# Row sums gathered on VectorE, half swaps by DMA, and respread quantization in an attention and ternary-layer kernel

## The diff under test

Three parts. (1) For chunks with c > 0, VectorE adds the AB and C exponentials into `acc` as well, folds `acc` once behind C, and the RS entry is one matmul; the separate diagonal sum `accd` goes. (2) In the ring, the two half copies of each rotation move from VectorE to two DMAs that SyncE issues one entry after the unit's end, and VectorE's multiply and add run three entries after it instead of one. The start stage keeps the copies. (3) The 32 passes that sum the weight's magnitudes come every 2 entries from entry 4 (before: every 4); the 32 pieces of quantization come every 7 entries from entry 86 (before: every 5 from 26 entries behind the start of head 6). Besides, the loads behind the last Q unit are issued two entries later, and the wait for a reused buffer of exponentials is for the adds in place of the RS matmuls.

```diff
         n_ += 1
         MASK_DONE[r_] = n_
+
 ADD_DONE = {}
 FOLD_DONE = {}
-DIAG_DONE = {}
 n_ = 0
-nd_ = 0
 for r_ in range(R):
     k_, h_, c_, j_ = RING[r_]
     if k_ == "pair":
-        if j_ == 0:
-            ADD_DONE[r_] = n_ + 1
-        else:
-            n_ += 1
-            ADD_DONE[r_] = n_
-        if j_ == 2 * c_ - 1:
-            n_ += 1
-            FOLD_DONE[4 * h_ + c_] = n_
+        n_ += j_ > 0
+        ADD_DONE[r_] = n_ + (j_ == 0)
     if k_ == "AB" and c_:
-        nd_ += 1
-        DIAG_DONE[4 * h_ + c_] = nd_
+        n_ += 3
+        ADD_DONE[r_] = n_
+    if k_ == "C" and c_:
+        n_ += 1
+        ADD_DONE[r_] = n_
+        n_ += 1
+        FOLD_DONE[4 * h_ + c_] = n_
 UNITS = []
...
     for h_ in (2 * g_, 2 * g_ + 1):
         UNITS += [("K", h_, c) for c in range(CH)] + [("Q", h_, c) for c in range(CH)]
-QS_AT = NSTART + 24 * 3
+QS_AT = NSTART + 36
 UNITS.insert(QS_AT, ("QS", 0, 0))
 NPROJ = len(UNITS)
 UNITS += [("F", 0, m) for m in range(NT)]
 UNIT_OF = {u: i for i, u in enumerate(UNITS)}
 ROPES = [i for i, u in enumerate(UNITS) if u[0] in "KQ" and u[0] != "QS"]
+QSTART = sum(u < NSTART for u in ROPES)
 ROPE_OF = {u: q for q, u in enumerate(ROPES)}
...
     k_, h_, c_, j_ = RING[r_]
     if k_ != "RS" and h_ >= 2:
-        assert END_IT[UNIT_OF[("Q", h_, c_)]] <= r_ - 5 and END_IT[UNIT_OF[("K", h_, c_)]] <= r_ - 5
+        assert END_IT[UNIT_OF[("Q", h_, c_)]] <= r_ - 7 and END_IT[UNIT_OF[("K", h_, c_)]] <= r_ - 7
         assert END_IT[UNIT_OF[("V", h_ // 2, 7)]] <= r_ - 2
 IT_K = END_IT[UNIT_OF[("K", H - 1, CH - 1)]]
 IT_Q = END_IT[NPROJ - 1]
...
 NQ = 32
-QA_AT = {4 + 4 * k: k for k in range(NQ)}
-QB_AT = {FIRST_R[6] + 26 + 5 * k: k for k in range(NQ)}
-assert max(QA_AT) < FIRST_R[6] and max(QB_AT) < FIRST_R[14] - 8
+QA_AT = {4 + 2 * k: k for k in range(NQ)}
+QB_AT = {86 + 7 * k: k for k in range(NQ)}
+assert max(QA_AT) + 4 < END_IT[QS_AT] < min(QB_AT) - 2 and max(QB_AT) < FIRST_R[14] - 8
 P2_CB = [1, 1, 1, 1, 2, 2, 2, 2, 3, 3, 3, 3, 0, 0, 0, 0]
...
         aE, aI, aU, aT, aR, aN, aQ = [sem(n) for n in ("aE", "aI", "aU", "aT", "aR", "aN", "aQ")]
         aW = sem("aW")
-        vM, vA, vD, vC, vX, vR, vN = [sem(n) for n in ("vM", "vA", "vD", "vC", "vX", "vR", "vN")]
+        vM, vA, vC, vX, vR, vN = [sem(n) for n in ("vM", "vA", "vC", "vX", "vR", "vN")]
         v0s, vSt, vAg, vNb, vT, vQs, vTh, vQ, v2 = [sem(n) for n in ("v0s", "vSt", "vAg", "vNb", "vT", "vQs", "vTh", "vQ", "v2")]
         gB = sem("gB")
         dX = [sem(f"dX{i}") for i in range(4)]
         dTx = [sem(f"dTx{i}") for i in range(3)]
         dC, dC2, dTab = sem("dC"), sem("dC2"), [sem(f"dTab{i}") for i in range(CH)]
+        dHs = [sem(f"dHs{i}") for i in range(3)]
         dWk, dWq, dWv = sem("dWk"), sem("dWq"), sem("dWv")
         dSo = [sem("dSo0"), sem("dSo1")]
         dWf = [sem("dWf0"), sem("dWf1")]
...
                         rab = ring_pos("AB", h, c)
                         ab = ET[EXP_OF[rab] % NET]
                         cc = ET[EXP_OF[ring_pos("C", h, c)] % NET]
-                        e.wait_ge(vM, MASK_DONE[ring_pos("C", h, c)])
                         if c:
                             e.wait_ge(vA, FOLD_DONE[ci])
-                            e.wait_ge(vD, DIAG_DONE[ci])
-                            e.matmul(sc[:, 0:512], one[:, :], ACCF[ci % 2][:, :], start=True, stop=False)
-                            e.matmul(sc[:, 128:512], one[:, :], ACCD[ci % 2][:, :], start=False, stop=False)
-                            e.matmul(sc[:, 0:128], one[:, :], ab[:, 0:128], start=False, stop=False)
-                        else:
-                            e.matmul(sc[:, 0:512], one[:, :], ab[:, 0:512], start=True, stop=False)
-                            e.matmul(sc[:, 128:512], one[:, :], ab[:, 512:896], start=False, stop=False)
+                            e.matmul(sc[:, 0:512], one[:, :], ACCF[ci % 2][:, :], start=True, stop=True).then_inc(pS, 1)
+                            return
+                        e.wait_ge(vM, MASK_DONE[ring_pos("C", h, c)])
+                        e.matmul(sc[:, 0:512], one[:, :], ab[:, 0:512], start=True, stop=False)
+                        e.matmul(sc[:, 128:512], one[:, :], ab[:, 512:896], start=False, stop=False)
                         e.matmul(sc[:, 384:512], one[:, :], ab[:, 896:1024], start=False, stop=False)
                         e.matmul(sc[:, 256:512], one[:, :], cc[:, 0:256], start=False, stop=True).then_inc(pS, 1)
                         return
...
                         rp = RING_OF_EXP[x - NET]
                         kp, hp, cp, jp = RING[rp]
                         e.wait_ge(pP, x - NET + 1)
-                        if kp == "pair":
+                        if kp == "pair" or cp:
                             e.wait_ge(vA, ADD_DONE[rp])
                         else:
                             e.wait_ge(pS, ring_pos("RS", hp, cp) + 1)
-                            if kp == "AB" and cp:
-                                e.wait_ge(vD, DIAG_DONE[4 * hp + cp])
                     e.wait_ge(pS, r + 1)
                     n = 256 if kind == "C" else 1024
                     e.activation(out=ET[x % NET][:, 0:n], in_=sc[:, 0:n], func=AF.Exp, scale=INV_SQRT_D,
...
                     q = ROPE_OF[u]
                     rr, tt = RR[q % 3], TT[q % 2]
                     e.wait_ge(aU, u + 1)
-                    e.tensor_copy(rr[0:64, 512:1024], rr[64:128, 0:512]).then_inc(vC, 1)
-                    e.tensor_copy(rr[64:128, 512:1024], rr[0:64, 0:512]).then_inc(vC, 1)
+                    if u < NSTART:
+                        e.tensor_copy(rr[0:64, 512:1024], rr[64:128, 0:512]).then_inc(vC, 1)
+                        e.tensor_copy(rr[64:128, 512:1024], rr[0:64, 0:512]).then_inc(vC, 1)
                     if h == 0 and kind == "K":
                         e.wait_ge(dTab[c], 16)
                     if q >= 2:
                         e.wait_ge(vR, q - 1)
-                    e.wait_ge(vC, 2 * q + 2)
+                    if u < NSTART:
+                        e.wait_ge(vC, 2 * q + 2)
+                    else:
+                        e.wait_ge(dHs[q % 3], 32 * ((q - QSTART) // 3 + 1))
                     e.tensor_tensor(out=tt[:, :], in0=rr[:, :], in1=tab[:, c * 1024:(c + 1) * 1024],
                                     op=ALU.mult).then_inc(vX, 1)
                     if h >= 3 and c == 0:
...
                         if n > 1:
                             e.wait_ge(vA, n - 1)
                         e.tensor_tensor(out=acc[:, :], in0=prev[:, :], in1=et[:, :], op=ALU.add).then_inc(vA, 1)
-                        if j == 2 * c - 1:
-                            e.wait_ge(vA, n)
-                            if ci >= 2:
-                                e.wait_ge(pS, ring_pos("RS", (ci - 2) // 4, (ci - 2) % 4) + 1)
-                            e.tensor_tensor(out=ACCF[ci % 2][:, :], in0=acc[:, 0:512], in1=acc[:, 512:1024],
-                                            op=ALU.add).then_inc(vA, 1)
                     elif kind == "AB":
                         tri2 = bass.AP(tri, 0, [[128, 128], [0, 2], [1, 128]])
                         blk = bass.AP(et, 0, [[1024, 128], [512, 2], [1, 128]])
                         e.tensor_tensor(out=blk, in0=blk, in1=tri2, op=ALU.mult).then_inc(vM, 1)
                         e.tensor_tensor(out=et[:, 896:1024], in0=et[:, 896:1024], in1=tri[:, :], op=ALU.mult).then_inc(vM, 1)
                         if c:
+                            n = ADD_DONE[r]
+                            e.wait_ge(vA, n - 3)
                             e.wait_ge(vM, MASK_DONE[r])
+                            e.tensor_tensor(out=acc[:, 0:512], in0=acc[:, 0:512], in1=et[:, 0:512], op=ALU.add).then_inc(vA, 1)
+                            e.tensor_tensor(out=acc[:, 640:1024], in0=acc[:, 640:1024], in1=et[:, 512:896], op=ALU.add).then_inc(vA, 1)
+                            e.wait_ge(vA, n - 1)
+                            e.tensor_tensor(out=acc[:, 896:1024], in0=acc[:, 896:1024], in1=et[:, 896:1024], op=ALU.add).then_inc(vA, 1)
+                    elif kind == "C":
+                        e.tensor_tensor(out=et[:, 0:128], in0=et[:, 0:128], in1=tri[:, :], op=ALU.mult).then_inc(vM, 1)
+                        if c:
+                            n = ADD_DONE[r]
+                            e.wait_ge(vA, n - 1)
+                            e.wait_ge(vM, MASK_DONE[r])
+                            e.tensor_tensor(out=acc[:, 256:512], in0=acc[:, 256:512], in1=et[:, 0:256], op=ALU.add).then_inc(vA, 1)
+                            e.wait_ge(vA, n)
                             if ci >= 2:
                                 e.wait_ge(pS, ring_pos("RS", (ci - 2) // 4, (ci - 2) % 4) + 1)
-                            e.tensor_tensor(out=ACCD[ci % 2][:, :], in0=et[:, 128:512], in1=et[:, 512:896],
-                                            op=ALU.add).then_inc(vD, 1)
-                    elif kind == "C":
```

(27 more changed lines are left out.)

## The program it belongs to

```python
xn = layernorm(x)                                   # no affine part
q, k, v = (xn @ w for w in (wq, wk, wv))            # 16 heads of 128
q, k = rope(q), rope(k)     # [x1*cos - x2*sin, x1*sin + x2*cos], halves of 64
attn = softmax(causal(q @ k.T / sqrt(128)))
scale = mean(abs(weight))
w_t = clip(round(weight / (scale + 1e-10)), -1, 1) * scale
y = x + (attn @ v) @ wo + (xn @ w_t.T + bias)
```

## Where the time went without the edit

| what | value |
| --- | --- |
| time, median of 3 | 1480.93 us (1480.81 to 1481.75) |
| profiled execution, its own time | 1480.49 us |
| its span in the profile (slowest core) | 1478.9 us |
| TensorE busy | 1404.7 us (95%) |
| VectorE busy | 758.5 us (51%) |
| ScalarE busy | 579.2 us (39%) |
| chain that ended last | PE 82%, DVE 7%, DMA 6%, issue 3% |

### One profiled run, no edit

How to read it: one execution, slowest core, us unless ns; L and a number is a source line. 1 busy time by engine, 2 the same in 40 slices (tenths; PEclk the granted TensorE clock), 3 DMA queues, 4 the chain that set the end, 5 groups by cost and what they waited for, 6 DMA issues and landing times.

```text
span 1478.9 us, 24400 instructions; the slowest of 8 cores (1466.4 to 1478.9 us)
## 1 busy us (share of the span) xinstructions
PE 1404.7 (95%) x7858; PEld 758.0 (51%) x7858; DVE 758.5 (51%) x1293; ACT 579.2 (39%) x763; POOL 113.6 (8%) x96
## 2 busy tenths in 40 slices
PE   2677999999999999999999999998999999999999
PEld 1434664574574475466457447444444444444444
DVE  3556447647746746986986886874420100100121
ACT  3434466666666555555555555554410000000000
POOL 0000000000000000000000000000011121122232
PEclk9989999999999999999999999999999999999999
DMA  8885742633444225297386477228563452455254
GB/s 213 190 233 108 101 86 72 119 72 84 98 86 101 44 29 100 68 166 140 86 140 140 93 129 136 51 101 192 149 219 111 100 155 94 105 130 115 87 156 128
DMA packets 190457, 174.76 MB, mean 118 GB/s; under 512 B 89344, under 2 KB 155008, under 8 KB 188288
## 3 DMA queue, kind: packets, MB, share of 16 engines
q1 hardware_dynamic: 121744, 117.36, 30.3%
q0 software_dynamic: 57792, 33.56, 17.7%
q10 hardware_dynamic: 10800, 22.29, 4.1%
HBM read 157.45 MB, written 36.70 MB: 131 GB/s over the span
## 4 chain that ended last, share of the span: by engine, by line
PE 82%; DVE 7%; DMA 6%; issue 3%; ACT 1%; DVEq 0%; SPq 0%; ACTq 0%; POOLq 0%
PE pj L359 24%; PE pj L347 14%; PE sc L476 7%; PE sc L459 6%; PE pv L476 4%; PE pj L476 4%; PE pv L459 3%; PE pj L459 3%; PE pj L335 3%; PE sc L392 2%; PE sc L393 2%; PE pv L417 2%; PE pv L416 2%; DVE tt L659 2%; DMA wk_s<-wk 2%
## 5 line engine op out<-in xcount | busy, mean ns | idle before, releaser
L562 ACT ACTIVATE et<-sc,bias 128x1024 bf16<-128x1024 f32 x320 | 315.2, 985 | 252.6 <-PE sc L393 156.4
L359 PE MATMUL pj<-xnT,wk_s 128*128 128x512 bf16 x1024 | 247.4, 384 | 14.0 <-ACT xnT L513 10.9
L347 PE MATMUL pj<-wv_s,xnT 128*128 128x256 bf16 x2048 | 246.3, 274 | 15.1 <-ACT xnT L513 7.8
L359 PE MATMUL pj<-xnT,wq_s 128*128 128x512 bf16 x1024 | 244.5, 381 | 6.4 <-ACT rr L532 6.3
L347 PEld LDWEIGHTS pj<-wv_s,xnT 128*128 128x128 bf16 x2048 | 200.1, 98 | 59.1 <-issue 16.2
L359 PEld LDWEIGHTS pj<-xnT,wk_s 128*128 128x128 bf16 x1024 | 100.2, 99 | 128.6 <-issue 20.3
L659 DVE TENSOR_TENSOR tt<-rr,tab_s 128x1024 bf16<-128x1024 bf16 x128 | 156.8, 1225 | 14.8 <-DVE rr L653 1.9
L359 PEld LDWEIGHTS pj<-xnT,wq_s 128*128 128x128 bf16 x1024 | 99.6, 98 | 122.2 <-issue 10.6
L679 DVE TENSOR_TENSOR acc<-acc,et 128x1024 f32<-128x1024 f32 x96 | 117.4, 1223 | 48.4 <-ACT et L562 47.1
L745 DVE TENSOR_TENSOR ob<-sc,xa 128x512 f32<-128x512 f32 x32 | 22.1, 692 | 185.2 <-PE sc L476 174.0
L800 POOL TENSOR_TENSOR xa<-xa,bs 128x512 f32<-128x512 f32 x64 | 80.9, 1264 | 357.2 <-DMA xa<-x 236.6
(11 more groups left out here) (97 smaller groups left out, 1472.3 us busy)
## 6 DMA issues: line engine op xcount, KB each, us to landing
wst<-wf SPq DMA_DIRECT2D x64, 512.0 KB, 4.4
xst<-x SPq DMA_DIRECT2D x16, 1024.0 KB, 7.7
xa<-x SPq DMA_DIRECT2D x64, 256.0 KB, 3.9
y<-ob ACTq DMA_DIRECT2D x64, 256.0 KB, 3.8
wk_s<-wk POOLq DMA_DIRECT2D x8, 1024.0 KB, 12.7
wv_s<-wv POOLq DMA_DIRECT2D x8, 1024.0 KB, 11.0
wq_s<-wq POOLq DMA_DIRECT2D x8, 1024.0 KB, 10.7
wtT_scr<-wtT SPq DMA_DIRECT2D x32, 256.0 KB, 3.3
```

The lines of the kernel that those rows point to most:

```text
L347: mm = e.matmul(bank[:, (k // 16) * 256:(k // 16 + 1) * 256], cols(xnT, eb * S + tile * 128, 128, NT * S), cols(wv, eb * 256, 256, NT * 25 ...
L359: mm = e.matmul(bank[:, :], cols(w, s * 256 + (a % 2) * 128, 128, NT * 256), cols(xnT, s * S + c * 512, 512, NT * S), start=(s == 0), stop ...
L562: e.activation(out=ET[x % NET][:, 0:n], in_=sc[:, 0:n], func=AF.Exp, scale=INV_SQRT_D, bias=bias3[:, :]).then_inc(aE, 1)
```

## Measured

The kernel now needs 0.98% more time.

The changed kernel took 1495.94 us (median) against 1481.34 us before, both on the same chip: ratio 1.0098, 95% interval 1.0081 to 1.0115. That is 14.6 us slower. Some executions fall in a second, slower state, in which the cores of a die show a lower granted clock (one of the four here, at 1542.99 us), and every ratio and interval in this text compares the undisturbed executions alone. The profiled execution took 1495.47 us; its slowest core is core 0 with a span of 1493.9 us, where before it was core 1 with 1478.9.

The account below looks back on a forecast made before the run. TensorE was taken to set the pace in the attention ring. The sum was 1480.9 - 18.2 (row-sum matmuls) + 4 (new waits) = 1466.7, rounded down to 1466 us for thinner quantization, range 1460 to 1476.

Parts of the forecast that it names:

- 18.2 us saved on TensorE: In the attention ring, dropping four row-sum matmuls in each of 48 chunks saves 0.38 us a chunk, 18.2 us.
- 4 us of new waits: TensorE waits added to the time: 2 us for the ring's last row sum, 2 us for half swaps behind weight loads.
- 0.38 us a chunk come off TensorE: In row-sum entries of 48 ring chunks, the four matmuls behind the first go, saving 0.38 us each, 18.2 us.
- VectorE's work breaks even: VectorE loses half copies in 112 rotations, some 69 us, and gains adds of 83 us, less the dropped diagonal add.
- the last chunk's row sum stands uncovered: The fold behind C delays row sums 1.2 us; three entries cover it except in the ring's last chunk, charged 2 us.
- 2 us for swaps that stand behind a longer transfer: Swaps land in about 3 us with two entries in hand; some behind 4.4 us weight loads on SyncE cost 2 us.
- strongest counter-case: Late swaps stall VectorE, delaying masks and folds; TensorE waits 0.4 us at 112 units, 45 us, about 1508 us; slower 0.14.

## Looking back

### Why the prediction was wrong

The forecast was 1466 us, from 18.2 us saved on TensorE and 4 us of new waits (2 for the last row sum, 2 for swaps behind a longer transfer). The time was 1495.9 us.

**Main cause.** The 18 us were saved, and 33 us of new TensorE waits and lower clock were added by two consequences of moving the half swaps to SyncE's DMAs: swaps that SyncE issued late, and last loads that came later and bunched. On the slowest core of each, 164.7 + 839.0 + 84.6 + 390.6 us (start, ring up to the ternary layer's first tile, ternary stage inside the ring, rest) became 164.0 + 847.7 + 91.6 + 390.6. Against a ring that is 43 x 0.38 = 16.3 us shorter, the late swaps cost 25 us there (9 to 25 over the cores). Against a ternary stage 1.9 us shorter, 9 us were lost there (some 17 on the cores that were fastest before), 1.5 of them at the last row sum and the rest behind the last loads. Issuing the swaps from ScalarE, with nothing else altered, brought the ring to 821.6 to 826.3 us and the time to 1476.4 us; putting the last loads back two entries earlier, alone, brought the ternary stage from 91.6 to 93.8 us down to 79.6 to 87.5 and the time to 1484.6 us; both together took 1470.3 us, 0.9924 of the kernel before (0.9902 to 0.9947).

**Right: 0.38 us a chunk come off TensorE.** The forecast took four matmuls off each of 48 row sums. With the reloads of the projection weights left out, so that no swap was late, the ring took 818.6 to 821.3 us where 839.0 less 16.3 is 822.7.

**Right: VectorE's work breaks even.** It was busy 757.9 us, before 758.5. The four short adds were dearer than scaled from a 512-wide one (1.96 us a chunk where 1.73 was estimated), which did not matter. That the copies left did matter: with the half copies back on VectorE and the new row sums and quantization places kept, TensorE waited for VectorE's masks, 20 us of gaps in the ring in place of 6, and the kernel took 0.9994 of the time before (0.9984 to 1.0003). Beside the copies these two parts gain nothing.

**Right: the last chunk's row sum stands uncovered.** The forecast charged 2 us for TensorE's wait for VectorE's last fold; it cost 1.5.

**Wrong: 2 us for swaps that stand behind a longer transfer.** The step failed in what it looked at. It took the landing time of small transfers, forecast at about 3 us and measured at a median of 2.6 us, and asked how often a swap stands behind another in the queue. It did not ask when SyncE gets to issue the swap. SyncE runs its program in order, and ahead of a swap stand waits for the quantization and for the transposes of its pieces. Beside a 1 MB weight load such a transpose landed in 10.2 us, and a swap whose data was ready at 642.2 us was issued at 654.4. On average 7.8 of 112 units a core were issued over 3 us late, up to 13.9 us; two entries of about 2.4 us do not cover that. Then the chain that the forecast named as its strongest counter-case ran: VectorE stood at the rotation in program order, a 0.2 us mask behind it came late, TensorE waited. The counter-case was the right mechanism, put at 45 us as many small waits; it came as two to four waits of over 2 us a core in the ring, up to 8.3 us.

**The weight loads were the trigger, SyncE's order the fault.** Leaving out the weight loads cured the ring, but so did another queue with the loads in place, and there the swaps beside a weight load landed no faster (5.1 us against 5.0, and 2.1 otherwise). So the late issue made the loss, and the weight loads made the issue late. The Trainium skill's page "DMA: Bandwidth & Descriptors", section "Issuing engines are not separate DMA queues", says that DMAs from any engine run on the same 16 DMA engines and interleave, and that another issuing engine saves only the time to initiate the DMA, "which is usually small relative to the DMA itself". The landing times here agree with the first half; as to the second, the time until the issue was the larger term, up to 13.9 us against 2 to 5, once the waits ahead of it in the issuer's program are counted.

**Missing: the last loads moved by two entries.** The forecast did not price this part at all. Issued 0.6 us behind a 2 MB load, four loads of 512 KB held SyncE for 16.24 us; 7 us behind it they took 1.89. The stores of the ternary tiles behind them came late, and TensorE waited 10.6 to 13.5 us for the tiles to be taken out of its accumulators. With the loads moved back alone 9.9 of the 14.0 us lost in this stage came back (means over the cores), and with ScalarE's swaps as well 6.8 of 14.5. What stays is open. The traces show one part of it: the load of output weights and the four loads also wait for the last rotation, which the change put two entries later, so the former starts 10.5 us behind the stage's first matmul where it started 4.1 us behind. How much is that and how much the transfers' competition was not separated.

**Missing: the clock after a wait.** In the ring the kernel before never fell below a granted clock of 1.00. At its long waits the changed kernel fell to 0.50 for 3 to 7 us at a time, where 16 matmuls took 3.62 us in place of 1.91, and for 10 to 14 us in the ternary stage, part of each still idle. On the slowest core TensorE worked 15.2 us of the ring and 4.6 us of the ternary stage at that level, and half of this, some 10 us, is the clock's part of the loss. The page "TensorE: Matmul & The Clock Gate" of the Trainium skill, Part 1, puts it as the lower level being the default and activity releasing it; the clock that fell to 0.50 inside a wait of 5.1 us and was back at 0.99 after 4.8 us of work agrees. With the copies back on VectorE, TensorE had 20 us of short waits in the ring, none over 1.9 us, and the clock stayed at 1.00 there on two cores and fell once, for 3.4 us, on six.

### What to carry to other kernels

A small transfer that replaces two short instructions is priced by when its issuer reaches it, not by how long it takes to land: before putting a latency-critical DMA into an engine's program, read which waits stand ahead of it there, and issue it from the engine that produces its data. An engine that waits in order passes the delay on to the cheapest instruction behind it, here a 0.2 us mask that held TensorE for 5 us. Where TensorE is full, a few long waits cost more than many short ones of the same sum, since here the clock fell at the long ones. And a load moved by two entries is a change of its own and needs a price of its own.

### What the runs showed of the hardware that was not expected

- SyncE's issue of a DMA is not always short: four loads of 512 KB took 16.24 us to issue 0.6 us behind a 2 MB load on the same queue, and 1.89 us when 7 us lay between, with a 2 MB load of GpSimd under way both times.
- A 64 KB transfer inside the on-chip memory landed in a median of 2.1 us, and of 5.0 us while a 1 MB weight load of GpSimd was under way, whichever of the two queues it was issued on.
- A transpose of 128 x 1024 by DMA landed in a median of 3.1 us with no such load under way, and of 5.2 us beside one; the one shown took 10.2 us.
- In the ring and the ternary stage of the seven kernels' profiled executions, the granted clock fell at each of TensorE's 41 waits of 5 us or more, and at none of its 168 waits of 1.0 to 1.7 us.
